# Element 1's projections and values spaced out among the 26 front jobs of the second attention

## What was changed

The table that says before which front job each piece stands is altered for q's second half, for both halves of k and for the four quarters of the values; every engine still does the same work, and the orders on ScalarE, GpSimd and SyncE stay.

```diff
 BESIDE_FIRST = {("moments", 0, 3): 0, ("moments", 1, 2): 1, ("moments", 1, 3): 3,
-                ("turn", 2): 6, ("turn", 3): 8, ("q", 2): 8, ("q", 3): 9, ("k", 2): 10, ("k", 3): 11,
-                ("v", 0): 12, ("v", 1): 13, ("v", 2): 14, ("v", 3): 15}
+                ("turn", 2): 6, ("turn", 3): 8, ("q", 2): 8, ("q", 3): 11, ("k", 2): 14, ("k", 3): 17,
+                ("v", 0): 19, ("v", 1): 21, ("v", 2): 22, ("v", 3): 23}
```

## The program it belongs to

```python
def proj(W, b):
    return (inputs @ W.T + b).reshape(B, S, HEADS, HEAD_DIM)      # B, S, HEADS = 2, 1024, 16
q = proj(Wq, bq) / sqrt(HEAD_DIM)
k = proj(Wk, bk)
v = proj(Wv, bv)
scores = einsum('bqhd,bkhd->bhqk', q, k)
attn = softmax(scores, axis=-1)                                    # no mask here
ctx = einsum('bhqk,bkhd->bqhd', attn, v)
```

## The kernel as it stood

| what | value |
|---|---|
| time, median of 3 | 840.95 us |
| the profiled execution's own time | 842.61 us |
| its span | 840.8 us, granted clock 0.923 of full |
| busy: PE, DVE, ACT, POOL | 713.0, 686.0, 579.0, 140.4 us |
| front, first job's scores to the first second scores | 408.96 to 447.87 us |
| granted PE clock in 412 to 430, 430 to 436, 436 to 440, 440 to 448 us | 0.50, 0.82, 0.88, 0.50 |
| in 460 to 480 us: busy PE, DVE, ACT | 18.70, 19.48, 18.14 of 20 us, clock 1.00 |

### One profiled run, no edit

How to read it: one execution, slowest core, us unless ns; L and a number is a source line. 1 busy time by engine, 2 the same in 40 slices (tenths; PEclk the granted TensorE clock), 3 DMA queues, 4 the chain that set the end, 5 groups by cost and what they waited for, 6 DMA issues and landing times.

```text
span 840.8 us, 17402 instructions
## 1 busy us (share of the span) xinstructions
PE 713.0 (85%) x6973; PEld 279.8 (33%) x6973; DVE 686.0 (82%) x1183; ACT 579.0 (69%) x1129; POOL 140.4 (17%) x279
## 2 busy tenths in 40 slices
PE   4968899999999878887588999999999999997286
PEld 4523334433443344433231222222222222234265
DVE  5598797779778656996769999999999999875864
ACT  1242777777777758777434899999999899886260
POOL 6223000000000233431531000000000000023140
PEclk9875999999999998999766999999999999999588
DMA  8690011101100000003630010101101000000001
GB/s 281 194 272 28 4 42 40 42 4 41 41 5 3 2 1 1 0 2 112 151 126 27 3 40 3 40 3 41 32 11 41 2 3 4 2 3 2 1 1 50
DMA packets 25548, 35.66 MB, mean 42 GB/s; under 512 B 5705, under 2 KB 12580, under 8 KB 25124
## 3 DMA queue, kind: packets, MB, share of 16 engines
q1 hardware_dynamic: 25468, 34.55, 14.9%
HBM read 20.52 MB, written 14.02 MB: 41 GB/s over the span
## 4 chain that ended last, share of the span: by engine, by line
PE 46%; DVE 36%; ACT 8%; issue 5%; POOL 3%; DMA 1%; SPq 0%; POOLq 0%; DVEq 0%; ACTq 0%
PE ps L1489 16%; DVE nmax L1110 13%; PE ps L1458 10%; DVE nmax_far L1110 10%; PE ps L1429 6%; ACT probs L834 4%; PE ps L1398 2%; DVE nmax_far L1113 2%; POOL rstd L566 1%; ACT OS L823 1%; DVE bn L997 1%; DMA X<-x_in 1%; PE ps L1734 1%; PE ps L1471 1%; PE ps L1513 1%
## 5 line engine op out<-in xcount | busy, mean ns | idle before, releaser
L834 ACT ACTIVATE probs<-ps 128x512 f32<-128x512 f32 (+1 forms) x832 | 438.0, 579 | 118.3 <-PE ps L1458 65.1
L1110 DVE TENSOR_REDUCE nmax<-ps 128x2 f32<-128x1024 f32 (+1 forms) x224 | 266.1, 1200 | 14.8 <-PE ps L1429 9.8
L1489 PE MATMUL ps<-probs,Vx 128*9 128x256 f32 x3328 | 250.7, 377 | 9.7 <-ACT OS L823 7.6
L1110 DVE TENSOR_REDUCE nmax_far<-ps 128x2 f32<-128x1024 f32 (+1 forms) x160 | 190.6, 1191 | 9.8 <-PE ps L1429 8.7
L1429 PE MATMUL ps<-TK,TQ 48*128 48x512 bf16 (+3 forms) x896 | 164.8, 380 | 33.8 <-DVE nmax L1110 15.7
L1458 PE MATMUL ps<-TQ,TK 51*128 51x512 bf16 (+3 forms) x896 | 161.7, 369 | 5.7 <-ACT probs L834 1.8
L1458 PEld LDWEIGHTS ps<-TQ,TK 51*128 51x128 bf16 x896 | 41.3, 93 | 167.5 <-ACT probs L834 151.7
L1489 PEld LDWEIGHTS ps<-probs,Vx 128*9 128x9 f32 x3328 | 51.8, 88 | 125.2 <-issue 66.4
L615 POOL TENSOR_TENSOR nmax<-nmax,zeros 128x16 bf16<-128x16 f32 x32 | 7.0, 220 | 467.5 <-DVE nmax L1118 406.3
L1429 PEld LDWEIGHTS ps<-TK,TQ 48*128 48x128 bf16 x896 | 43.1, 95 | 78.7 <-DVE nmax L1110 37.2
L1438 PE MATMUL ps<-half_bf 64*128 64x128 bf16 (+2 forms) x384 | 28.6, 227 | 0.0
(11 more groups left out here) (240 smaller groups left out, 807.3 us busy)
## 6 DMA issues: line engine op xcount, KB each, us to landing
stack<-arena SPq DMA_DIRECT2D x8, 768.0 KB, 4.2
TQ<-stack SPq DMA_DIRECT2D x32, 192.0 KB, 3.6
TK<-stack SPq DMA_DIRECT2D x32, 192.0 KB, 4.5
stack<-arena SPq DMA_DIRECT2D x8, 512.0 KB, 4.5
stack<-arena SPq DMA_DIRECT2D x8, 256.0 KB, 2.4
arena<-down_in SPq DMA_DIRECT2D x1, 1536.0 KB, 7.9
X<-x_in SPq DMA_DIRECT2D x2, 512.0 KB, 6.8
TMP<-rope_in SPq DMA_DIRECT2D x1, 1024.0 KB, 11.2
```

The costliest lines, as they stand in the source:

```text
L834: act.activation(probs[:, s % 2, j, 0:width], ps[:, second_bank(L, n, s, j), 0:width], ACT.Exp, scale=SCALE).then_inc(exps, 1)
L1110: dve.tensor_reduce(dst[:, :, pairs[0]], ps[:, at:at + 2, 0:keys], AX.X, ALU.max, negate=True)\
L1489: ins = pe.matmul(ps[32 * j:32 * j + VW, VALUE_BANK, q0:q1], Vx[:, n, kt, j, :], probs[:, s % 2, j, off:off + q1 - q0], start=(first and p ...
```

## Measured

Change in run time: +1.6%.

The changed kernel takes 852.17 us, the median of 6 runs (850.26 to 859.25); the kernel before, run beside it, takes 840.23 us (836.42 to 843.77). The ratio is 1.0158, with a 95% interval from 1.0128 to 1.0188: some 13.3 us slower (10.8 to 15.8). The ratio applied to the 840.95 us of before gives 854.2 us. The profiled execution of after took 852.83 us, with a span of 851.0 us.

A forecast was written before the change was run, and what follows sets the result against it. The prediction took the late last quarter, k's second part and the maxima's transfers to bound the second scores: 450.4 + 2.5 + 5.5 = 458.4 instead of 447.87 us; 9 us of delay kept, giving 850.0 us, range 846.5 to 853.

The forecast's parts named there:

- two fixed orders: ScalarE's and GpSimd's work on late k ahead of the maxima's split; k's second part, behind the late values, ahead of the maxima's transfer.
- VectorE's work on job 17: Front, VectorE's row maxima: spacing cuts idle, so job 17 comes near 436.3 instead of 438.60 us.
- the transpose of the maxima: TensorE behind job 17: maxima turned near 441.4 instead of 438.88 us, as their split ends near 441.3.
- The last quarter of the values: Before job 23: ends near 450.4 us at low clock, near 447 at full clock; before, 435.75.
- k's second part: ScalarE makes it behind its copy of the values; ends 2.2 to 2.5 us after the values' last quarter.
- the 5.5 us: From the end of k's second part through the DRAM store to both maxima loads landed: estimated 5.5 us.
- the gain by spacing: Front: spaced projection halves cut VectorE's idle from 1.3 us or more to about 1; gain some 2 us.
- the forecast 10.5 us: Second scores begin at 458.4 instead of 447.87 us at low clock; delay forecast as 7 to 10.5 us.
- some of the delay comes back: At the second scores VectorE's and TensorE's backlog is gone; the rest of the delay stays, taken as 9 us.
- the forecast of 9 us: Net delay of the whole kernel, after some of the 7 to 10.5 us at the second scores comes back.
- the other case: Full clock in the values' stretch: last quarter ends near 447 us, second scores begin near 455.

## Looking back

### Why the prediction named the mechanism and missed the size

**The main cause.** The change delays the first second scores of the second attention, and everything behind them follows. TensorE computes the scores of a group of heads twice: first in jobs of one bank pair each, from which VectorE takes the row maxima, and again, as second scores, when these maxima have come back through DRAM. The 26 jobs that run ahead of the first second scores are "the front"; q, k and the values of batch element 1 are computed between them, and pieces of that q and k ("parts", in bf16) go to DRAM on the same queue as the maxima. From the first job's scores to the first second scores it takes 49.4 us after, and 38.9, 35.4 and 35.8 us in three profiles of before; from there to the last of the second scores it takes 316 to 317 us in each. Against the two shorter fronts (35.6 us) the delay is 13.8 us, against the mean of all three 12.7 us, and the time rose by 13.3 us (10.8 to 15.8). The first two parts of the delay are shown one after the other by altering the changed kernel, the third is what is left:

- 5.9 us: the values' last quarter comes late, ScalarE makes k's second bf16 part only behind the values, and SyncE's queue sends the row maxima only behind that part. With the maxima sent ahead of the parts the front is 43.5 us, and the kernel takes 845.7 us instead of 852.2.
- 4.0 us: k comes late, and GpSimd does its subtraction for the parts of k before it splits the maxima, for which TensorE waits 5.11 us. With the maxima split first as well the front is 39.5 us and the kernel takes 843.1 us.
- 3.8 us: what is left against 35.6 us. The spaced TensorE stays at half clock through the front, where two of the three profiles of before have the full clock from k on. VectorE's longer waits in the front show it: 1.94, 0.98, 0.99, 0.78, 0.59 and three of 0.79, together 7.65 us, in the run with both orders altered, against 1.94, 1.24, 0.15 and 0.59, together 3.92 us, in one of before. Most of it, 2.8 us, lies behind job 17, where the late values are: from the start of VectorE's work on that job to the second scores it takes 12.1 us there and 9.3 us in all three profiles of before. That the clock alone makes this part is argued from these rows; no run held the clock and spaced the work.

These sizes come from one profile of each kernel. The timed ratios to before, 1.0158, 1.0082 and 1.0031, give 6.4, 4.3 and 2.6 us for the three; the last is not clear of nothing (from 0.1 below to 5.3 above).

**Right: slower, by two fixed orders.** The prediction put the end of ScalarE's and GpSimd's orders on the path. Its times hold when the changed kernel's front, which began 1.4 us later in its profile than in the first profile of before, is shifted back by that: VectorE's work on job 17 at 436.3 (predicted 436.3), the transpose of the maxima on TensorE at 441.4 (predicted 441.4), the first second scores at 458.3 (predicted 458.4). The last agreement is closer than its terms. The last quarter of the values ended 0.3 us earlier than forecast, and k's second part followed it in 2.2 us and not 2.5; the 5.5 us from that part to the loads landed, up to the second scores, measured 6.0 (453.7 to 459.75). The 5.5 us had been taken from about 5 us before, a stretch that holds 1.6 us of waiting for the maxima themselves and leaves out the landing of the loads, about 2 us in the changed kernel; that these two nearly cancel is luck. With only the values late and k in its old place, the wait on the loads was 5.91 us and the kernel took 846.5 us; with q and k late and the values within a job of their old places, TensorE's wait for GpSimd was 5.11 us, none was on the loads, and the kernel took 847.1 us. Each half of the change is slower alone.

**Wrong: the base of the sum.** The prediction counted the delay from second scores at 447.87 us, and the gain by spacing from projection halves of 2.08 us; both are from one profile of before, in which the full clock came late. Against that profile the delay is the forecast 10.5 us (49.4 less 38.9), and spacing brings job 17 forward by 2.3 us as forecast. But the kernel before has executions from 835.4 to 844.5 us, and in two further profiles k's halves took 1.12 us and the front 3.1 to 3.5 us less. Against those the delay is 13.8 us, and job 17 comes 1.0 us later in the spaced kernel, not 2 us earlier. With both orders altered the spaced kernel's front is still 39.5 us against 35.6, and its time of 843.1 us is not below that of before (839.9). So a gain of 2 us by spacing is not there: by the fronts it is a loss of 3.8 us, by the times a loss of 2.6 us that may be nothing.

**Wrong: that some of the delay comes back.** The prediction took 10.5 us down to 9 because the backlog of work at the second scores would be gone. From the first to the last of the second scores it took 316.7 us before and 316.0 after: 0.8 us at most comes back. With both steps the forecast of 9 us was too low; 850.0 us was predicted with a range to 853, the median of the changed kernel's runs is 852.2, and the ratio puts it at 854.2 (851.7 to 856.8).

**The clock.** The prediction took the values at half clock in its sum and gave the full clock as the other case; they ran at half (0.50 in every stretch from 440 to 460 us). In the two further profiles of before the granted clock rose about 16 us into the front, and TensorE had been busy 3.85 of the 4 us ahead of that; in the changed kernel it was busy 3.10 of the same 4 us, with a wait of 0.90 us in them, and the clock stayed at 0.50. Two things do not fit so simply. In the first profile of before the clock was still 0.50 after the same 3.85 of 4 us and rose only 7 us later. With q and k late and the values between them, TensorE was busy all the time from 427.0 to 438.6 us and the clock stayed at 0.50 throughout. By the Trainium skill, page "TensorE: Matmul & The Clock Gate", section "What's actually happening", the clock has just two levels and follows how busy TensorE has lately been. The two levels agree with the rows here (2.08 and 1.12 us for the same half of k); the dependence agrees for the changed kernel, and the two cases just named do not show it. What decides the moment of the rise stays open.

### What to carry to other kernels

Before you move a piece of work on one engine, follow its result through the fixed orders of all the others, the transfer queue's too: here work that only the fifth and later groups need stood ahead of what the first group waits for on GpSimd, ScalarE and SyncE, and was harmless only as long as it came early. If it must be late, put what is urgent ahead of it in those orders; that gave back 9.9 of the front's 13.8 us here. And when executions of the kernel before scatter by 1%, take two or three profiles of it before you price a gain in a stretch whose clock changes.

### What the runs showed of the hardware

- The moment at which TensorE gets its full clock differs between executions on the same instructions. Counted from the first job's scores, it came after about 16 us in three profiles (the two further ones of before, and the one with only the values late, which has the same order up to there) and after about 23 us in the first. The fronts of the two further profiles are 3.1 and 3.5 us shorter than that of the first.
- All four profiles of kernels with q and k spaced show a granted clock of 0.50 from 424 to 448 us, even the one in which the values fill the room between k's halves and TensorE is busy without a gap from 427.0 to 438.6 us. With both orders altered it was busy 8.00 of 8 us from 440 to 448, also at 0.50.
- The same 12 KB store of maxima to DRAM took 2.6 us (454.14 to 456.75) behind a part of 512 KB in the changed kernel, 2.6 us and 2.8 us in the two runs with half of the change, and 1.4 us in each profile of before. With the parts of element 1 behind it, it took 2.4 us in one run (444.79 to 447.18) and 1.4 us in another (439.84 to 441.23). By the Trainium skill, page "DMA: Bandwidth & Descriptors", section "Queues, rings and completion order", a transfer's completion shows only after the earlier writes of the same DMA engines. The store behind the 512 KB fits that; the 2.4 us with no part ahead need another reason, so no run here singles the reason out.
